# First phase of a three-phase vision tower: who writes the normalised tokens, and when

## Chip, cores and metric

The kernel runs on one core of one Trainium2 chip. The metric is the device time of one execution in microseconds (us); medians of several runs are compared.

## What is computed

The input holds 8 sequences of 1024 tokens with 29 features, so 8192 tokens. Only the first layer touches the change:

```python
h = tokens @ W + positions                       # (8, 1024, 128)
xn = (h - mean(h)) / sqrt(var(h) + 1e-5)         # over the 128 features of a token
q, k, v = xn @ W_Q, xn @ W_K, xn @ W_V           # 8 heads of 16
ret = (q k^T / 4 * decay, causal) v              # no softmax
normed = group_norm(ret) * gn_weight + gn_bias   # a head is a group
h = h + silu(xn @ W_G + normed) @ W_O
```

After that come a mixture of 6 experts (a gelu network of width 512, one expert per token), an attention over each sequence whose softmax runs over the queries, and a second mixture of 16 experts, one per sequence.

## The kernel before

There are three phases, one after the other: the first computes the tokens, the retention layer and the routing of each token to an expert; the second the experts; the third the attention and the last mixture. Each engine has its own instruction list, written out by hand, and the engines meet at semaphores, which only count up. `wait_ge(S[x], k)` stops an engine until counter x has reached k; what stands behind it in that engine's list waits too. `need` is the same wait, left out while its count is zero.

The first phase works on 16 groups of 512 tokens (GROUPS = 16), each of GT = 4 tiles of 128 tokens. Token on the partition, feature along the free dimension: group n of `h` is 128x512. A call of `step(n)` exists for each engine; in it an engine works on several groups at once. In step n:

- group n (`cur`): scores, masking, the product with the values (`pv`) and the carried state, in four parts c = 0 to 3. TensorE (PE) writes scores to `ps_s` (L467), VectorE (DVE) masks them into `prob` (L776), PE multiplies (`pv`, L478 and L483) and prepares the next state (`carry`, L503 and L504), DVE scales it (`carried`, L786).
- group n+1 (`nx1`): projections `query`, `gating`, `keys`, `values`, and `turn_k`, the transposition of the keys (L453), which ScalarE (ACT) copies to `k_out` (L647).
- group n+2 (`nx2`): token embedding `h0` (L403), mean and variance on DVE (`stats`, L762 and L769), the inverse deviation `r1` on ACT (`inverse`, L658 and L661), the product `nm1` = -mean * r1 on DVE (L873), the normalised tokens `xn`, written on GpSimd (POOL) in two passes over 128x512 (L375 times r1, L378 plus nm1), their transposition `turn_x` on PE (L412), and two copies of the result on ACT, `x_hi` and `xnT` (L647).
- group n-1 (`p1`): group norm, the silu (on ACT `e1`, `e2`, `sg`: L721, L723, L726), `act_T` = tc * sg on DVE (L904), and `project_out` on PE (L522), which waits for `act_T` and for `k_out`, since both use the same bank of PSUM.
- group n-2 (`p2`): the residual sum on DVE (L829), routing on DVE (L794 to L807), `places` on PE (L553 to L559), the normalised tokens to be sent on ACT (`send`, L744: four ACTIVATEs of 128x128 with scale and bias), and on POOL the scattering of the rows by indirect DMA (L352).

The order around the change in step n, where all of this exists (n from 2 to 13):

- PE: part 2 of group n (`pv`, `carry`), `scores(n, 3)`, `turn_k(n+1)`, `places(n-2)`, `turn_x(n+2)`, `project_out(n-1)`, part 3 of group n.
- ACT: `kk`, `inverse(n+2)`, `e1`, `e2`, `sg`, `k_out`, `x_hi`, `xnT`, `send`; then the next step with `sq`, `cen`, `xT`, the three copies of the query, and so on.
- DVE: `masked(n, 2)`, the routing of group n-2, `nm1`, `v_pad`, `act_T`, `carried(n, 2)`, `masked(n, 3)`, `rows`.
- POOL: `x_lo` (L361), scatter, `t2` (L370), the two passes of `xn`.

`places` waits for the state that `carried(n, 2)` writes, since both use the bank `ps_j`.

Of the kernel before, what the change touches and what calls it, by code (L numbers as in the profile page):

```python
# [9 lines left out]
ACT = mybir.ActivationFunctionType  # L10
# [7 lines left out]
P = 128  # L18
# [3 lines left out]
GT = 4  # L22
GROUPS = TILES // GT
GN = GT * P
# [59 lines left out]
def need(eng, s, count):  # L84

    if count > 0:
        eng.wait_ge(s, count)
# [83 lines left out]
def phase1(nc, ctx, ph, m, t, cst, out):  # L171

    h, ident, eps = m.h, m.ident, m.eps

    def sb(name, shape, dt=F32):
        return ph.enter_context(nc.sbuf_tensor("p1_" + name, shape, dt))
# [4 lines left out]
    def sem(name):  # L181
        return ctx.enter_context(nc.semaphore("p1_" + name))
# [30 lines left out]
    lv1, r1, nm1 = (sb(n, [P, GT]) for n in ("lv1", "r1", "nm1"))  # L213
    lv2, r2, lv3, r3, nm2 = (sb(n, [P, GT]) for n in ("lv2", "r2", "lv3", "r3", "nm2"))
    xn = sb("xn", [P, GT, P])
# [56 lines left out]
    S = {n: sem(n) for n in names}  # L272
# [7 lines left out]
    def valid(n):  # L280
        return 0 <= n < GROUPS

    def states(n, c):

        return 7 * (n // 2) + min(GT * (n % 2) + c + 1, TPB - 1) if n >= 0 else 0
# [39 lines left out]
    def gpsimd(pool):  # L325
        for i in (0, 1):
            pool.memset(x_sb[i][:, :, F_IN:FT], 0.0)
        pool.memset(w_tok[:, :], 0.0)
        pool.memset(eps[:, :], LN_EPS)
        pool.drain().then_inc(zero_first, 1)  # L330
        for dst in (wgate, v_pad[0], v_pad[1], m.w_r):
            pool.memset(dst[:], 0.0)
        pool.memset(ones_bf[:, :], 1.0)
        pool.memset(m.ones[:, :], 1.0)
        pool.memset(one[:, :], 1.0)
        pool.memset(eps_2[:, :], LN_EPS * LN_EPS)
        pool.drain().then_inc(zero_done, 1)

        def scatter(u):

            o = u % 2
            need(pool, m.s_scattered[o], 16 * GT * (u // 2))
            pool.tensor_copy(send[o][:, :, P].bitcast(U32), token[:, u * GT:(u + 1) * GT].bitcast(U32)
                             ).then_inc(S["token"], 1)
            pool.wait_ge(S["token"], u + 1)
            pool.sem_inc(passed, 1)
            pool.wait_ge(S["send"], u + 1)
            pool.sem_inc(passed, 1)
            pool.wait_ge(S["row"], 3 * u + 3)
            pool.sem_inc(passed, 1)  # L350
            for c in range(GT):
                pool.indirect_dma_start(  # L352
                    out=m.xs_dram, out_offset=bass.IndirectOffsetOnAxis(ap=row_i[o][:, c:c + 1], axis=0),
                    in_=send[o][:, c, :], in_offset=None).then_inc(m.s_scattered[o], 16)

        def step(n):
            nx2, nx1, p1, p3 = valid(n + 2), valid(n + 1), valid(n - 1), valid(n - 3)
            if nx1:
                pool.wait_ge(S["xnT"], n + 2)
                need(pool, S["k_ps"], n + 1)  # L360
                pool.tensor_tensor(x_lo[:, :], xnT[:, :], x_hi[:, :].bitcast(F32), ALU.subtract).then_inc(S["x_lo"], 1)  # L361
            if n == 3:
                pool.wait_ge(const_done, 16 * N_CONST)
            if p3 and valid(n):
                scatter(n - 3)
            if p1:
                pool.wait_ge(S["t1"], n)
                pool.wait_ge(S["g"], n)
                need(pool, S["tc"], n - 1)
                pool.tensor_tensor(t2[:, :], t1[:, :], gT[(n - 1) % 3][:, :], ALU.add).then_inc(S["t2"], 1)  # L370
            if nx2:
                pool.wait_ge(S["nm1"], n + 3)
                need(pool, S["xnT_ps"], n + 2)
                h_t = h[:, (n + 2) * GN:(n + 3) * GN].rearrange("p (c t) -> p c t", c=GT)
                pool.tensor_tensor(xn[:, :, :], h_t, r1[:, :].unsqueeze(2).to_broadcast([P, GT, P]),  # L375
                                   ALU.mult).then_inc(S["xn"], 1)
                pool.wait_ge(S["xn"], 2 * (n + 2) + 1)
                pool.tensor_tensor(xn[:, :, :], xn[:, :, :], nm1[:, :].unsqueeze(2).to_broadcast([P, GT, P]),  # L378
                                   ALU.add).then_inc(S["xn"], 1)
            if p3 and not valid(n):  # L380
                scatter(n - 3)

        for n in range(-2, GROUPS + 3):
            step(n)

    def tensor(pe):
# [19 lines left out]

        def turn_x(n):

            pe.wait_ge(S["xn"], 2 * n + 2)
            need(pe, S["v_pad"], n)  # L410
            for c in range(GT):
                mm = pe.transpose(ps_m[0][:, c * P:(c + 1) * P], xn[:, c, :], ident[:, :])  # L412
            mm.then_inc(S["xnT_ps"], 1)
# [150 lines left out]
        def step(n):  # L564
# [42 lines left out]
            if nx2:  # L607
                turn_x(n + 2)
# [27 lines left out]
    def scalar(act):  # L636
# [9 lines left out]
        def copy(dst, src, s):  # L646
            act.activation(dst, src, ACT.Copy).then_inc(S[s], 1)  # L647
# [7 lines left out]
        def inverse(n):  # L655

            act.wait_ge(S["st1"], 2 * (n + 1))
            act.activation(lv1[:, :], mv1[:, :, 1], ACT.Ln, bias=eps[:, 0:1]).then_inc(S["r1"], 1)  # L658
            act.wait_ge(S["r1"], 2 * n + 1)
            need(act, S["xn"], 2 * n)  # L660
            act.activation(r1[:, :], lv1[:, :], ACT.Exp, scale=-0.5).then_inc(S["r1"], 1)  # L661

        def step(n):
            nx2, nx1, p1, p2 = (valid(n + k) for k in (2, 1, -1, -2))
            if p1:
                act.wait_ge(S["pv"], 4 * n)
                need(act, S["var_ps"], n - 1)
# [14 lines left out]
            if n == -1:  # L682
                inverse(1)
# [32 lines left out]
                copy(kk[(n + 1) % 2][:, :], ps_m[1][:, :], "k")  # L716
            if nx2 and n != -1:
                inverse(n + 2)
            if p1:
                act.wait_ge(S["tc"], n)  # L720
                act.activation(e1[:, :], tc[:, :], ACT.Exp, scale=-1.0).then_inc(S["sig"], 1)  # L721
                act.wait_ge(S["sig"], 3 * n - 2)
                act.activation(e2[:, :], e1[:, :], ACT.Ln, bias=one[:, 0:1]).then_inc(S["sig"], 1)  # L723
                act.wait_ge(S["sig"], 3 * n - 1)
                need(act, S["act_T"], n - 1)
                act.activation(sg[:, :], e2[:, :], ACT.Exp, scale=-1.0).then_inc(S["sig"], 1)  # L726
            if nx1:
                act.wait_ge(S["kT_ps"], n + 2)
                need(act, S["st_ps"], states(n - 1, 3))
                copy(k_out[(n + 1) % 2][:, :, :], ps_m[1][:, :].rearrange("p (c d) -> p c d", c=GT), "k_out")  # L730
# [8 lines left out]
            if p2:  # L739
                act.wait_ge(S["nm2"], n - 1)  # L740
                need(act, m.s_scattered[n % 2], 16 * GT * ((n - 2) // 2))
                for c in range(GT):
                    i = (n - 2) * GT + c
                    ins = act.activation(send[n % 2][:, c, 0:P], h[:, i * P:(i + 1) * P], ACT.Identity,  # L744
                                         scale=r3[:, c:c + 1], bias=nm2[:, c:c + 1])
                ins.then_inc(S["send"], 1)

        for n in range(-2, GROUPS + 3):
            step(n)
# [190 lines left out]

    phase = Shared()
    phase.sync, phase.gpsimd, phase.tensor, phase.scalar, phase.vector = sync, gpsimd, tensor, scalar, vector
    m.n_tables = 10
    m.S1 = S
# [809 lines left out]
```

## Time and profile before

| | |
|---|---|
| median of 3 runs | 795.38 us (794.53 to 796.01) |
| the profiled execution's own time | 794.94 us |
| its span in the trace | 793.1 us |
| busy: PE, DVE, ACT, POOL | 686.8, 507.5, 382.6, 312.5 us |
| first phase | the first 330 us or so of the span |

Busy times are averages over three different phases; the first phase has to be read by itself. Its steps repeat in pairs, since a sequence is two groups. All times of rows below are microseconds from the start of the span.

### The profile page before, as it was taken

Reading aid. Unit: us, or ns where it says so; the run is one execution under the profiler, and the core shown is the slowest. Engines: PE = TensorE matmul, PEld = TensorE weight load, DVE = VectorE, ACT = ScalarE, POOL = GpSimd, SP = SyncE. Lnnn points to the kernel's source line nnn. Section 1 sums busy time; section 2 is a strip of 40 time slices with the busy share of each in tenths; the row PEclk is TensorE's granted clock in tenths of the full one; section 3 lists DMA queues with packets and bytes.
Section 4 is the critical chain, followed back from the end, with each engine's and each line's share of the span. In section 5 each row is a group of like instructions: output and inputs, shape, how many; then the busy total and the mean of one; then the engine's idle time right before and its main releaser. Section 6 shows DMA issues by size and latency. Waiting matters only on the chain.

```text
span 793.1 us, 15142 instructions
## 1 busy us (share of the span) xinstructions
PE 686.8 (87%) x5080; PEld 505.1 (64%) x5080; DVE 507.5 (64%) x1474; ACT 382.6 (48%) x788; POOL 312.5 (39%) x341
## 2 busy tenths in 40 slices
PE   2889999999999998359999993899999999999983
PEld 1556666666666666359999991566656666565652
DVE  3367777777777776555565545667767686776633
ACT  2455666666666665433444333344343443534332
POOL 3132454545444442516665662416052442603010
PEclk9999999999999999669999997999999999999997
DMA  8200000000000000045222213000101010000001
GB/s 228 79 5 5 18 18 18 20 22 24 21 18 16 15 15 15 32 114 155 92 80 77 80 56 93 28 26 1 54 0 54 1 53 27 0 27 2 26 15 39
DMA packets 51027, 33.15 MB, mean 42 GB/s; under 512 B 14468, under 2 KB 47480, under 8 KB 50712
## 3 DMA queue, kind: packets, MB, share of 16 engines
q1 hardware_dynamic: 45372, 22.35, 10.5%
q0 software_dynamic: 4416, 9.09, 3.2%
q10 hardware_dynamic: 1164, 0.76, 0.4%
q8 instruction: 42, 0.69, 0.4%
q14 instruction: 33, 0.27, 0.1%
HBM read 18.90 MB, written 14.72 MB: 42 GB/s over the span
## 4 chain that ended last, share of the span: by engine, by line
PE 63%; DVE 18%; issue 7%; POOL 5%; ACT 4%; DMA 2%; SPq 0%; POOLq 0%; DVEq 0%; ACTq 0%
PE p_ps_a L1382 10%; PE ps_y L1084 8%; PE p_ps_r L478 4%; PE p_ps_s L467 3%; DVE p_prob L776 3%; PE ps_h L1074 2%; PE ps_h L1075 2%; PE p_ps_r L483 2%; DVE p_top_n L1573 2%; PE ps_h L1076 2%; POOL p_xn L378 2%; PE p_ps_s L1370 2%; PE p_ps_s L1372 2%; PE p_ps_s L1371 2%; PE p_ps_m L522 2%
## 5 line engine op out<-in xcount | busy, mean ns | idle before, releaser
L1502 ACT ACTIVATE p_prob<-p_ps_s,p_top_n 128x1024 f32<-128x1024 f32 x64 | 71.4, 1116 | 148.8 <-PE p_ps_a L1382 89.8
L1382 PE MATMUL p_ps_a<-p_prob,p_xs 128*128 128x512 f32 x256 | 123.0, 604 | 13.0 <-DVE p_xs L1581 13.0
L1573 DVE TENSOR_REDUCE p_top_n<-p_ps_s 128x1 f32<-128x1024 f32 x64 | 77.9, 1217 | 36.6 <-PE p_ps_s L1372 36.6
L1047 POOL DMA_INDIRECT yt_dram<-y_sb,to x74 | 72.2, 976 | 54.1 <-DVE y_sb L1177 38.2
L776 DVE TENSOR_TENSOR p_prob<-p_ps_s,p_causal 128x1024 f32<-128x1024 f32 x64 | 78.0, 1218 | 13.2 <-PE p_ps_s L467 13.2
L352 POOL DMA_INDIRECT xs_dram<-p_send,p_row_i x64 | 62.9, 983 | 40.0 <-ACT p_send L744 18.8
L1382 PEld LDWEIGHTS p_ps_a<-p_prob,p_xs 128*128 128x128 f32 x256 | 45.3, 191 | 52.3 <-issue 42.8
L1084 PE MATMUL ps_y<-w,hid 128*128 x592 | 71.8, 275 | 0.0
L1370 PE MATMUL p_ps_s<-p_x_hi,p_k_hi 128*128 128x512 f32 x128 | 68.0, 531 | 2.7 <-DVE p_k_lo L1587 1.5
L1084 PEld LDWEIGHTS ps_y<-w,hid 128*128 128x128 f32 x592 | 69.0, 192 | 0.0
L1328 POOL TENSOR_TENSOR p_xn<-h,p_rs 128x512 f32<-128x512 f32 x14 | 14.3, 1041 | 127.1 <-DVE p_nm L1594 127.1
L1112 ACT ACTIVATE hid<-ps_h 128x1024 f32<-128x1024 f32 x37 | 37.9, 1023 | 41.5 <-PE ps_h L1076 41.5
L478 PE MATMUL p_ps_r<-p_prob,p_v_pad 128*32 128x128 f32 x1024 | 41.2, 279 | 10.7 <-DVE p_prob L776 10.7
L1371 PE MATMUL p_ps_s<-p_x_lo,p_k_hi 128*128 128x512 f32 x128 | 50.4, 394 | 0.0
L1372 PE MATMUL p_ps_s<-p_x_hi,p_k_lo 128*128 128x512 f32 x128 | 50.4, 393 | 0.0
L467 PE MATMUL p_ps_s<-p_q,p_kk 32*128 32x256 f32 x512 | 45.7, 426 | 0.3 <-DVE p_wgate L899 0.3
L1074 PE MATMUL ps_h<-x_hi,w_hi 128*128 128x256 f32 x148 | 45.7, 309 | 0.1
L478 PEld LDWEIGHTS p_ps_r<-p_prob,p_v_pad 128*32 128x32 f32 x1024 | 24.1, 109 | 33.1 <-DVE p_prob L776 13.6
L1177 DVE COPY y_sb<-ps_y 128x256 f32<-128x256 f32 x37 | 15.7, 425 | 45.9 <-PE ps_y L1084 45.9
L375 POOL TENSOR_TENSOR p_xn<-h,p_r 128x512 f32<-128x512 f32 x16 | 16.7, 1042 | 69.1 <-DVE p_nm L873 69.0
L1075 PE MATMUL ps_h<-x_lo,w_hi 128*128 128x256 f32 x148 | 42.7, 289 | 0.0
L1076 PE MATMUL ps_h<-x_hi,w_lo 128*128 128x256 f32 x148 | 42.1, 285 | 0.0
(235 smaller groups left out, 1622.6 us busy)
## 6 DMA issues: line engine op xcount, KB each, us to landing
xe<-xs_dram SPq DMA_DIRECT2D x37, 129.0 KB, 2.2
out<-p_o_sb SPq DMA_DIRECT2D x16, 256.0 KB, 2.3
back<-yt_dram SPq DMA_DIRECT2D x7, 512.0 KB, 4.0
w<-in_L_ffn_w SPq DMA_DIRECT2D x12, 256.0 KB, 5.0
yt_dram<-y_sb,to POOLq DMA_INDIRECT x74
xs_dram<-p_send,p_row_i POOLq DMA_INDIRECT x64, 2.4
we<-in_L_ffn_We SPq DMA_DIRECT2D x4, 256.0 KB, 2.9
be<-in_L_ffn_be SPq DMA_DIRECT2D x1, 1024.0 KB, 5.2
```

Of the source, the lines that this page charges most:

```text
L352: pool.indirect_dma_start(out=m.xs_dram, out_offset=bass.IndirectOffsetOnAxis(ap=row_i[o][:, c:c + 1], axis=0), in_=send[o][:, c, :], in_o ...
L467: mm = pe.matmul(ps_s[:, p, 0:2 * P], kk[g][rows, cs], q2[g][rows, :, cs], start=True, stop=True)
L478: mm = pe.matmul(ps_r[32 * pr:32 * pr + 32, c * P:(c + 1) * P], v_pad[g][:, c, pr, 2 * r:2 * r + 2, :], prob[c % 2][:, 2 * pr + r, :], sta ...
L776: dve.tensor_tensor(prob[c % 2][:, :, :].rearrange("p (a r) t -> p a (r t)", r=2), ps_s[:, :, 0:2 * P], causal[:, :, :].rearrange("p (a r) ...
L1047: pool.indirect_dma_start(out=m.yt_dram, in_=y_sb[(j - 1) % NY][:, s, :], in_offset=None, out_offset=bass.IndirectOffsetOnAxis(ap=to[(j - ...
L1084: mm = pe.matmul(ps_y[o][:, s * P:(s + 1) * P], hid[o][:, k, s * P:(s + 1) * P], m.w2[:, bass.ds(off + k * P, P)], start=(k == 0), stop=(k ...
L1370: pe.matmul(s, k_hi[g][:, ks], hi, start=True, stop=False)
L1371: pe.matmul(s, k_hi[g][:, ks], lo, start=False, stop=False)
L1372: mm = pe.matmul(s, k_lo[g][:, ks], hi, start=False, stop=True)
L1382: mm = pe.matmul(half(ps_a, hf), xs[kt % 2][:, :], half(prob[kt % 2], hf), start=(kt == 0), stop=(kt == TPB - 1))
L1502: act.activation(prob[kt % 2][:, :], ps_s[kt % 2][:, :], ACT.Exp, bias=top_n[:, kt:kt + 1], accum_out=sum_s[:, kt:kt + 1]).then_inc(S["exp ...
L1573: dve.tensor_reduce(top_n[:, kt:kt + 1], ps_s[kt % 2][:, :], AXX, ALU.max, negate=True).then_inc(S["top"], 1)
```

## The change

The two POOL passes over `xn` go. ACT gets a function `normal(n)`, which writes the same tile in four ACTIVATEs of 128x128, with `r1` as scale and `nm1` as bias for each token, and counts `xn` up once a group instead of twice. In steps 0 to 13 it stands in ACT's list behind `sg` and ahead of `k_out`; in the steps -2 and -1, which fill the pipeline, behind `kk` and `inverse`.

```diff
@@ POOL, step(n)
-            if nx2:
-                pool.wait_ge(S["nm1"], n + 3)
-                need(pool, S["xnT_ps"], n + 2)
-                h_t = h[:, (n + 2) * GN:(n + 3) * GN].rearrange("p (c t) -> p c t", c=GT)
-                pool.tensor_tensor(xn[:, :, :], h_t, r1[:, :].unsqueeze(2).to_broadcast([P, GT, P]),
-                                   ALU.mult).then_inc(S["xn"], 1)
-                pool.wait_ge(S["xn"], 2 * (n + 2) + 1)
-                pool.tensor_tensor(xn[:, :, :], xn[:, :, :], nm1[:, :].unsqueeze(2).to_broadcast([P, GT, P]),
-                                   ALU.add).then_inc(S["xn"], 1)
@@ PE, turn_x(n)
-            pe.wait_ge(S["xn"], 2 * n + 2)
+            pe.wait_ge(S["xn"], n + 1)
@@ ACT, inverse(n)
-            need(act, S["xn"], 2 * n)
+            need(act, S["nm1"], n)
@@ ACT, new
+        def normal(n):
+
+            act.wait_ge(S["nm1"], n + 1)
+            need(act, S["xnT_ps"], n)
+            for c in range(GT):
+                i = n * GT + c
+                ins = act.activation(xn[:, c, :], h[:, i * P:(i + 1) * P], ACT.Identity,
+                                     scale=r1[:, c:c + 1], bias=nm1[:, c:c + 1])
+            ins.then_inc(S["xn"], 1)
@@ ACT, step(n)
             if nx2 and n != -1:
                 inverse(n + 2)
+            if nx2 and n < 0:
+                normal(n + 2)
             if p1:
...
                 act.activation(sg[:, :], e2[:, :], ACT.Exp, scale=-1.0).then_inc(S["sig"], 1)
+            if nx2 and cur:
+                normal(n + 2)
             if nx1:
                 act.wait_ge(S["kT_ps"], n + 2)
```

## Rows read from the trace of the kernel before

**Rows 1.** Busy time of each engine in two stretches: one pair of steps; the second phase's start.

```profile
core 0: us, PE busy (x) PEld busy (x) DVE busy (x) ACT busy (x) POOL busy (x), PEclk, DMA share, GB/s
119.56:156.37 36.81, 34.06 (x363) 23.87 (x360) 27.40 (x83) 24.49 (x55) 17.97 (x18) 1.00 0.07 19
...
345.00:355.00 10.00, 9.09 (x52) 8.33 (x53) 3.93 (x9) 3.29 (x6) 0.37 (x2) 0.64 0.48 117
```

**Rows 2.** Chain that ended last, one step: start, length, what.

```profile
150.03 0.17 DVE p_nm L873
...
150.27 1.04 POOL p_xn L375
...
151.38 1.38 POOL p_xn L378
```

**Rows 3.** PE in time order, the same step: start, length, instructions [idle before <-releaser].

```profile
149.22 0.65 PE L478 MATMUL p_ps_r<-p_prob,p_v_pad 128*32 128x128 f32 x16 [0.53 <-DVE p_prob L776]
...
151.30 0.66 PE L453 MATMUL p_ps_m<-ident,p_kk 128*128 128x128 f32 x4
152.16 0.38 PE L553 MATMUL p_ps_j<-next_row,ident 128*128 128x30 f32 x2 [0.20 <-issue]
...
152.80 0.66 PE L412 MATMUL p_ps_m<-ident,p_xn 128*128 128x128 f32 x4 [0.17 <-POOL p_xn L378]
153.30 1.06 PE L522 MATMUL p_ps_m<-p_wo,p_act_T 128*128 128x128 f32 x8
```

**Rows 4.** PE in time order, the transposition of h in two steps that follow each other.

```profile
123.78 0.63 PE L533 MATMUL p_ps_j<-ident,h 128*128 128x128 f32 x4 [0.25 <-issue]
...
141.97 0.63 PE L533 MATMUL p_ps_j<-ident,h 128*128 128x128 f32 x4 [0.70 <-issue]
```

**Rows 5.** PE in time order, step n = 2.

```profile
78.55 0.38 PE L553 MATMUL p_ps_j<-next_row,ident 128*128 128x30 f32 x2 [0.25 <-DVE p_state L786]
```

**Rows 6.** ACT in time order, the step of rows 3.

```profile
149.59 0.63 ACT L726 ACTIVATE p_sg<-p_e 128x512 f32<-128x512 f32 x1
151.99 0.60 ACT L647 ACTIVATE p_k_out<-p_ps_m 128x512 f32<-128x512 f32 x1 [1.77 <-PE p_ps_m L453]
...
154.47 1.64 ACT L744 ACTIVATE p_send<-h,p_nm,p_r 128x128 f32<-128x128 f32 x4
156.01 0.58 ACT L668 ACTIVATE p_sq<-p_ps_r 128x512 f32<-128x512 f32 x1
```

**Rows 7.** DVE in time order, the step of rows 3.

```profile
150.70 1.15 DVE L904 TENSOR_TENSOR p_act_T<-p_tc,p_sg 128x512 f32<-128x512 f32 x1
151.78 0.28 DVE L786 TENSOR_TENSOR p_state<-p_ps_j,p_state_scale 128x128 f32<-128x128 f32 x1
```

**Rows 8.** PE in time order, steps 14 and 15, which have no `turn_x`.

```profile
297.37 0.66 PE L453 MATMUL p_ps_m<-ident,p_kk 128*128 128x128 f32 x4
297.87 0.30 PE L553 MATMUL p_ps_j<-next_row,ident 128*128 128x30 f32 x2
...
298.81 1.13 PE L522 MATMUL p_ps_m<-p_wo,p_act_T 128*128 128x128 f32 x8 [0.53 <-ACT p_k_out L647]
...
312.58 0.41 PE L553 MATMUL p_ps_j<-next_row,ident 128*128 128x30 f32 x2
...
312.95 1.14 PE L522 MATMUL p_ps_m<-p_wo,p_act_T 128*128 128x128 f32 x8
```

**Rows 9.** DVE and ACT in time order, step 14.

```profile
296.16 0.68 DVE L904 TENSOR_TENSOR p_act_T<-p_tc,p_sg 128x512 f32<-128x512 f32 x1
...
298.07 0.60 ACT L647 ACTIVATE p_k_out<-p_ps_m 128x512 f32<-128x512 f32 x1 [2.59 <-PE p_ps_m L453]
```

**Rows 10.** POOL and ACT in time order, while the pipeline is filled.

```profile
14.23 1.09 POOL L375 TENSOR_TENSOR p_xn<-h,p_r 128x512 f32<-128x512 f32 x1 [10.58 <-DVE p_nm L873]
...
15.39 1.04 POOL L378 TENSOR_TENSOR p_xn<-p_xn,p_nm 128x512 f32<-128x512 f32 x1
...
28.20 0.60 ACT L647 ACTIVATE p_k_out<-p_ps_m 128x512 f32<-128x512 f32 x1 [1.79 <-PE p_ps_m L453]
```

More of the change, by code:

```diff
@@ L659, in inverse @@
             act.wait_ge(S["r1"], 2 * n + 1)
-            need(act, S["xn"], 2 * n)
+            need(act, S["nm1"], n)
             act.activation(r1[:, :], lv1[:, :], ACT.Exp, scale=-0.5).then_inc(S["r1"], 1)
+        def normal(n):
[6 more added lines that the diff above has]
+            ins.then_inc(S["xn"], 1)
         def step(n):
-            nx2, nx1, p1, p2 = (valid(n + k) for k in (2, 1, -1, -2))
+            nx2, nx1, cur, p1, p2 = (valid(n + k) for k in (2, 1, 0, -1, -2))
             if p1:
```

## The prediction

> **What bounds the kernel now.** I read the busy times by stretch first. Two steps of the first phase take 36.8 us and PE is busy in 34.06 of them; DVE works 27.4, ACT 24.5, POOL 18.0 [rows 1]. So PE is nearly the bound, and all that an edit on the other engines can win is PE's idle time, plus the little by which PE's instructions overlap better when nothing stops them. Then I read the chain that ended last. It seems to promise more: from `nm1` it runs through both POOL passes, 1.04 and 1.38 us [rows 2], and on to `turn_x`, in every step from 2 to 13. But a chain names only the last releaser, not by how much it was last. For that I read PE in time order. In a step PE stops at four places. Two lie elsewhere: 0.53 us ahead of `pv(n, 2)`, for the masked scores [rows 3], and 0.25 or 0.70 us, by turns, ahead of the transposition of `h` [rows 4]. Two touch the change: 0.20 us ahead of `places`, and 0.17 ahead of `turn_x`, for POOL [rows 3]. For two steps 2 x 0.53 + 0.25 + 0.70 + 2 x (0.20 + 0.17) = 2.75 us, which is what the stretch has idle, so no stop is missed. The 0.20 is labelled issue; in step 2 the same gap is put down to DVE's state [rows 5], for which `places` does wait.
>
> **The passes leave POOL.** 1.04 + 1.38 us a group [rows 2], 16 groups, some 38 us. POOL isn't the bound, so that alone is worth nothing.
>
> **They arrive on ACT.** The nearest row is almost the same work: four ACTIVATEs of 128x128 with scale and bias (`send`) take 1.64 us together [rows 6]. Is there room? `sg` ends at 149.59 + 0.63 = 150.22 [rows 6], `nm1` is there at 150.03 + 0.17 = 150.20 [rows 2], and ACT then waits until 151.99, 1.77 us, for the keys [rows 6]. `normal` would run from 150.23 to 151.87, 0.12 ahead of `k_out`. So `k_out`, first in the queue behind it, isn't late, and neither are `x_hi`, `xnT` and `send`. Both ends of the slot follow from the same masked scores, so it doesn't drift. This cover is thin: past 151.99 each further us of `normal` delays `k_out`, for which `project_out` waits.
>
> **turn_x.** Its data would be ready at 151.87 + 0.05 = 151.92 (POOL ends at 151.38 + 1.38 = 152.76 and PE starts at 152.80; I round the distance up) instead of 152.80 [rows 2, 3]. PE can't use all of that: at 151.92 it isn't through `places` yet.
>
> **places, by way of DVE.** `act_T` takes 1.15 us beside the POOL passes [rows 7]; in step 14, without POOL beside it, the same instruction takes 0.68 [rows 9]. It starts at 150.70, and POOL's first pass ends at 151.31. I take 0.68, between the ends 0.68 and 1.15, since the row without POOL has the same shape. Then it ends at 151.38; `carried(n, 2)`, which now starts at 151.78 [rows 7], starts at about 151.31, and the state is there for PE at about 151.69. PE itself comes later: `turn_k` starts at 151.30 [rows 3] and, unhindered, `places` follows 0.50 behind (297.37 to 297.87) [rows 8], so at 151.80, not 152.16.
> The Trainium skill bears on that choice ("SBUF — State Buffer", section "Who interferes with whom"): a DVE instruction with two SBUF inputs and a GpSimd instruction that reads SBUF exclude each other for a whole instruction, in order of their start. By that rule the whole 0.47 us is POOL's and goes with it, 0.57 us a step in the reckoning below; if `act_T` were long for a reason of its own, `places` would stay where it is and a step would win 0.17. This trace has the lengths 1.15 and 0.68, which fit the rule.
>
> **How far a step shrinks.** `places` at 151.80, `turn_x` at most 0.37 behind (312.58 to 312.95) [rows 8], at 152.17: past 151.92, so `xn` no longer decides. `project_out` is 0.50 behind `turn_x` [rows 3]: 152.67. But it needs `k_out` too, which ends at 151.99 + 0.60 = 152.59 [rows 6], and PE starts 0.14 after such an end (298.07 + 0.60 = 298.67 to 298.81) [rows 8, 9]: 152.73. Against 153.30 that is 0.57 us a step. That it exceeds the 0.37 us idle is no slip: a matmul's end in the trace lies 0.16 us behind the point where the next may start (297.37 + 0.66 = 298.03, against 297.87) [rows 8], and this overlap comes back where a stop goes.
> What is late next is `k_out`, behind `turn_k`, a path that the change doesn't shorten. `x_hi` starts with the end of `turn_x`, 0.63 us earlier, and ACT works from there through `send` to `sq` without a stop [rows 6], so its list moves by more than PE's 0.57 and holds nothing back. Steps with this pattern: n = 2 to 13, twelve; 12 x 0.57 = 6.8 us.
>
> **Steps 0 and 1** have no routing, so `nm1` comes several DVE instructions earlier and there is no `places`. I count nothing; with the same win they could add 1.1.
>
> **Filling the pipeline.** For group 0 POOL starts at 14.23 and is done at 16.43 [rows 10]; `normal` from 14.23 on would be done at 15.87. Group 1's `normal` stands between `kk` and `k_out`, where ACT has 1.79 us idle [rows 10] for 1.64, so no loss. Together 0.5, between 0 and 0.6.
>
> **The sum.** 6.8 + 0.5 = 7.3 us off 794.94, the profiled execution's own time (span 793.1 and 1.8 around it), makes 787.6. The median of the runs is 0.44 above it, so I expect a median of 788.1 us. The later phases should only start earlier. One risk is in that: the second phase begins with PE's granted clock at 0.5 (1.2 GHz) and regains 2.4 GHz within the stretch from 345 to 355, where the mean is 0.64 [rows 1]; 2 us more or less at the low level are 1 us of work. That is most of the likeliest case's own range, 786.8 to 789.6.
>
> **Rivals.**
> *Only a part closes* (20%). With `act_T` still long, `places` stays at 152.16 and only 0.17 us goes: 12 x 0.17 + 0.5 = 2.5, a median of 792.9. If both gaps close without the overlap, 12 x 0.37 + 0.5 = 4.9, 790.4. Against it: the 0.68 us without POOL.
> *The chain means what it says* (4%). `xn` is ready 0.88 us earlier, and if PE followed, 12 x 0.88 + 0.6 = 11.2 us, 784.2. Against it: `k_out` and PE's own order.
> *The win is given back at PE's other stops* (7%): the 0.53 us ahead of `pv(n, 2)` grows by what is won. It would if DVE were the bound; the median is then 794.9, by the start's 0.5. Against it: DVE has 9.4 us idle in 36.8 [rows 1].
> *ACT becomes the late engine* (5%), the one on the other side. `k_out` is queued behind `normal`. Once `normal` ends later than 152.56 (2.33 us in place of 1.64), `project_out` starts after 153.30 and a step loses; for more than 1.6 us in all it takes 0.18 us a step (12 x 0.18 less the start's 0.5), a `normal` of 2.51 us. At 3.3 us, twice `send`'s price, a step loses 0.97, less 0.5 in all 11 us, 806.5. For it: a slack of only 0.12 us. Against it: `send` keeps 1.64 us beside other engines' work.
>
> **How the numbers follow.** The likeliest case has 64%; with the partial and the literal one faster has 0.88. 0.2%, 1.6 us, is about what a measurement of this kernel can tell from no change; same 0.07, slower 0.05. The range starts at 786.2, short of the literal case, and ends at 793.0, behind the partial ones.
>
> **What would show it.** Right: two steps take about 35.7 us; `act_T` 0.68; no stop of PE ahead of `places` and `turn_x`, and one under 0.1 us ahead of `project_out`, for `k_out`; ACT's 1.77 us ahead of `k_out` down to about 0.1; four ACTIVATEs in 1.64. Wrong: `act_T` still at 1.15; `k_out` starting later than 0.03 us behind `turn_k`'s end; over 0.6 us ahead of `pv(n, 2)`; a second phase over 1 us longer or shorter than it was.

## The result and the profile after

The changed kernel takes 788.25 us (median of 4 runs, 787.66 to 789.12) against 795.35 us before (4 runs, 794.53 to 796.01). The ratio is 0.9912, with an interval of 0.9895 to 0.9929: 7.1 us less. Two later sets gave 0.9910 (0.9896 to 0.9925) and 0.9925 (0.9914 to 0.9937). The profiled execution took 789.12 us, its span is 787.3.

Line numbers moved by up to 9: `turn_x` is L403 now, `project_out` L513, `k_out` L638, `send` L749, `act_T` L909, `carried` L791, and `normal` is L660. First the whole page's busy times of the changed kernel: engine, busy us, share, instructions.

```profile
PE 685.4 (87%) x5080; PEld 504.8 (64%) x5080; DVE 500.4 (64%) x1474; ACT 409.5 (52%) x852; POOL 274.8 (35%) x309
```

POOL lost 37.7 us, ACT gained 26.9, and DVE, whose instructions are the same ones, lost 7.1. Of these 7.1 us, 5.6 are `act_T` (16 x 1034 ns before, 16 x 682 ns now); 1.7 are two preparations of weights at the start, which ran beside POOL's passes over group 0 (a CAST of 128x128, 1.06 us, now 0.22, and a TENSOR_TENSOR of 128x128, 1.15 us, now 0.29), and 0.6 came back on `nm1`. `act_T`'s own summary (count, duration in ns: least, median, most) in the changed kernel:

```profile
L909 DVE TENSOR_TENSOR p_act_T<-p_tc,p_sg x16: 679/680/692, 58.7 to 317.4; 128x512 f32<-128x512 f32 x16
```

None of the 16 is long any more. Now the step that answers to [rows 3], [rows 6] and [rows 7], in the changed kernel; it lies 2.16 us earlier. PE in time order:

```profile
147.06 0.64 PE L469 MATMUL p_ps_r<-p_prob,p_v_pad 128*32 128x128 f32 x16 [0.53 <-DVE p_prob L781]
...
149.14 0.66 PE L444 MATMUL p_ps_m<-ident,p_kk 128*128 128x128 f32 x4
149.64 0.30 PE L544 MATMUL p_ps_j<-next_row,ident 128*128 128x30 f32 x2
...
149.91 0.64 PE L403 MATMUL p_ps_m<-ident,p_xn 128*128 128x128 f32 x4
150.58 1.13 PE L513 MATMUL p_ps_m<-p_wo,p_act_T 128*128 128x128 f32 x8
151.64 0.64 PE L469 MATMUL p_ps_r<-p_prob,p_v_pad 128*32 128x128 f32 x16
```

ACT and, below it, DVE:

```profile
147.44 0.63 ACT L729 ACTIVATE p_sg<-p_e 128x512 f32<-128x512 f32 x1
148.07 1.65 ACT L660 ACTIVATE p_xn<-h,p_nm,p_r 128x128 f32<-128x128 f32 x4
149.84 0.60 ACT L638 ACTIVATE p_k_out<-p_ps_m 128x512 f32<-128x512 f32 x1
150.58 0.60 ACT L638 ACTIVATE p_x_hi<-p_ps_m 128x512 fp32r<-128x512 f32 x1
```

```profile
148.55 0.68 DVE L909 TENSOR_TENSOR p_act_T<-p_tc,p_sg 128x512 f32<-128x512 f32 x1
149.15 0.28 DVE L791 TENSOR_TENSOR p_state<-p_ps_j,p_state_scale 128x128 f32<-128x128 f32 x1
```

What to see: both stops of PE, 0.20 us ahead of `places` and 0.17 ahead of `turn_x`, are gone; the 0.53 us ahead of `pv(n, 2)` is unchanged. The new stop, for `k_out`, is hard to see: only 0.03 us idle ahead of `project_out` (149.91 + 0.64 = 150.55, to 150.58), but it starts 0.67 us behind `turn_x` where it was 0.50 before. `project_out` starts 3.52 us behind `pv(n, 2)`; before it was 153.30 - 149.22 = 4.08. `k_out` starts 0.04 us behind the end of `turn_k`, with `normal` done 0.12 ahead of it.

To measure steps free of what happens at the start and between phases, I use one mark in all runs, the `logits` matmuls of step 2 and of the last step. First and last of 16, PE in time order, before the change:

```profile
72.98 1.13 PE L542 MATMUL p_ps_j<-p_wgate,p_hT 128*128 128x96 f32 x8
...
330.12 2.02 PE L542 MATMUL p_ps_j<-p_wgate,p_hT 128*128 128x96 f32 x8 [1.79 <-ACT p_hT L647]
```

and after it:

```profile
72.82 1.13 PE L533 MATMUL p_ps_j<-p_wgate,p_hT 128*128 128x96 f32 x8
...
323.93 2.02 PE L533 MATMUL p_ps_j<-p_wgate,p_hT 128*128 128x96 f32 x8 [1.79 <-ACT p_hT L638]
```

A pair of steps in full swing, columns as in [rows 1]:

```profile
108.65:144.48 35.83, 33.75 (x363) 23.77 (x359) 26.46 (x84) 27.93 (x62) 13.12 (x14) 1.00 0.08 20
```

It takes 35.83 us instead of 36.81, and PE is idle in 2.08 of it instead of 2.75: of the 0.98 us won, 0.67 are idle time and 0.31 is matmuls that follow each other more closely.

From the first mark to the last, 257.14 us became 251.11: 6.03 us in twelve steps, 0.50 a step. In the two other profiles of the changed kernel the same distance is 251.09 and 251.23, so this measure scatters by about 0.1 us where whole executions of one set scatter by up to 4 (787.76 to 791.53). I call it "the loop" below.

### The profile page after: what moved, and what is told of

Read it like the earlier page. It is cut to its first block, busy times and chain, and to the rows that moved or that the text cites. A ratio compares the mean times of both kernels' runs of the same rounds, so it can differ in the third digit from the quotient of the medians.

```text
span 787.3 us, 15174 instructions
## 1 busy us (share of the span) xinstructions
PE 685.4 (87%) x5080; PEld 504.8 (64%) x5080; DVE 500.4 (64%) x1474; ACT 409.5 (52%) x852; POOL 274.8 (35%) x309
## 4 chain that ended last, share of the span: by engine, by line
PE 69%; DVE 17%; issue 6%; ACT 4%; DMA 2%; POOL 1%; SPq 0%; DVEq 0%; POOLq 0%; ACTq 0%
PE p_ps_a L1387 10%; PE ps_y L1089 8%; PE p_ps_r L469 5%; PE p_ps_s L458 4%; PE p_ps_r L474 3%; DVE p_prob L781 3%; PE p_ps_m L513 2%; PE ps_h L1079 2%; PE ps_h L1080 2%; DVE p_top_n L1578 2%; PE ps_h L1081 2%; PE p_ps_s L1375 2%; PE p_ps_s L1377 2%; PE p_ps_s L1376 2%; PE p_ps_f L1452 2%
## 5 line engine op out<-in xcount | busy, mean ns | idle before, releaser
L361 POOL TENSOR_TENSOR p_x_lo<-p_xnT,p_x_hi 128x512 fp32r<-128x512 f32 x16 | 20.4, 1277 | 135.9 <-ACT p_xnT L638 135.9
```

## Experiments

### Each of the two gates by itself

The prediction says that PE is held by two things, `xn` from POOL and the state that `act_T` delays because POOL reads SBUF beside it. Four kernels make a square: before (both late), after (both early), and two with one of each.

**Early xn, slow act_T.** The changed kernel, and POOL makes its passes as well, into a tile nobody reads (operands shortened here; ACT also waits for these passes before it writes the next `r1`):

```diff
+            if nx2:
+                pool.wait_ge(S["nm1"], n + 3)
+                pool.tensor_tensor(xd[:, :, :], h_t, r1[...], ALU.mult).then_inc(S["xd"], 1)
+                pool.wait_ge(S["xd"], 2 * (n + 2) + 1)
+                pool.tensor_tensor(xd[:, :, :], xd[:, :, :], nm1[...], ALU.add).then_inc(S["xd"], 1)
```

> The changed kernel, and POOL makes its two passes over the same tokens as well, into a tile that nobody reads. So xn comes early from ACT, but POOL again reads SBUF beside act_T. Theory (two gates, xn and the state by way of act_T): act_T is back at about 1.15 us, the state is 0.47 us later, places starts where it did before, turn_x follows it 0.27 to 0.37 us behind without waiting for xn; a step wins 0.27 to 0.37 us of the 0.50 that the change brought, and with the start's 0.6 the time is about 790.9 us (790.2 to 791.8). Rival A (only the late xn mattered, POOL's port plays no part): 788.3, as the changed kernel. Rival B (act_T is everything): about 794.8.

790.97 us (5 runs), ratio 0.9944 (0.9931 to 0.9957); the loop takes 253.27, so 3.87 us of the 6.03 are left, 0.32 a step. PE in time order, one step of it:

```profile
149.37 0.66 PE L453 MATMUL p_ps_m<-ident,p_kk 128*128 128x128 f32 x4
150.24 0.38 PE L553 MATMUL p_ps_j<-next_row,ident 128*128 128x30 f32 x2 [0.20 <-issue]
150.58 0.64 PE L412 MATMUL p_ps_m<-ident,p_xn 128*128 128x128 f32 x4
151.05 1.06 PE L522 MATMUL p_ps_m<-p_wo,p_act_T 128*128 128x128 f32 x8
```

and `act_T`'s summary:

```profile
L919 DVE TENSOR_TENSOR p_act_T<-p_tc,p_sg x16: 681/1147/1153, 58.2 to 319.0; 128x512 f32<-128x512 f32 x16
```

The stop ahead of `places` is back and so is the long `act_T`, though nobody waits for POOL's result. So the 0.47 us of `act_T` are POOL's presence, not its lateness (POOL's first pass runs here from 148.34 to 149.38, `act_T` from 148.78 to 149.93). `turn_x` no longer stops for `xn` and follows 0.34 us behind `places`, not 0.64.

**Early state, late xn.** The kernel before with `carried(n, 2)` moved ahead of `act_T` in DVE's list, so that the state doesn't wait for `act_T`:

```diff
+            if cur:
+                carried(n, 2)
             if p1:
                 dve.wait_ge(S["sig"], 3 * n)
...
                 dve.tensor_tensor(act_T[:, :], tc[:, :], sg[:, :], ALU.mult).then_inc(S["act_T"], 1)
-            if cur:
-                carried(n, 2)
```

> The kernel before with one exchange on DVE: carried(n, 2) ahead of act_T. So the state comes early, but xn still late from POOL. Theory (two gates): places starts about 0.36 us earlier, turn_x then waits about 0.5 us for POOL and starts where it did: no change, 795.4 (within 0.8). Rival B (the state is the gate): 0.36 us in each of 12 steps, 4.3 us, 791.0.

796.2 us (11 runs), ratio 1.0002 (0.9993 to 1.0011), and the loop 257.14, the same to the hundredth. PE, one step:

```profile
151.47 0.66 PE L453 MATMUL p_ps_m<-ident,p_kk 128*128 128x128 f32 x4
151.96 0.30 PE L553 MATMUL p_ps_j<-next_row,ident 128*128 128x30 f32 x2
152.98 0.66 PE L412 MATMUL p_ps_m<-ident,p_xn 128*128 128x128 f32 x4 [0.61 <-POOL p_xn L378]
```

`places` is 0.49 us behind `turn_k` instead of 0.86, and all of it turns up as a longer wait for POOL. So the state alone is worth nothing, `xn` alone 0.32 us a step, both 0.50.

This kernel says one thing more on `act_T`, which stands behind `carried` here and so starts 0.70 us behind the start of POOL's first pass instead of 0.43. DVE and POOL, the same step:

```profile
151.14 0.89 DVE L906 TENSOR_TENSOR p_act_T<-p_tc,p_sg 128x512 f32<-128x512 f32 x1
```

```profile
150.44 1.04 POOL L375 TENSOR_TENSOR p_xn<-h,p_r 128x512 f32<-128x512 f32 x1 [3.84 <-DVE p_nm L873]
```

It takes 0.89 us instead of 1.15, and its end lies 0.55 us behind the end of POOL's first pass (151.48 to 152.03). Before the change that distance was 0.54 (151.31 to 151.85), in the shadow kernel 0.55 (149.38 to 149.93). So its length depends on when it starts; its end follows the end of the pass.

### The room ahead of k_out

In the changed kernel `normal` gets more ACTIVATEs of the same kind for the groups from 2 on, into a spare tile; one in the first kernel, three in the second:

```diff
+            for c in range(1 if n >= 2 else 0):      # 3 in the other kernel
+                i = n * GT + c
+                ins = act.activation(xd[:, c, :], h[:, i * P:(i + 1) * P], ACT.Identity,
+                                     scale=r1[:, c:c + 1], bias=nm1[:, c:c + 1])
             ins.then_inc(S["xn"], 1)
```

> The changed kernel with a fifth ACTIVATE of the same size in normal for the groups from 2 on, into a tile that nobody reads: 0.39 us more on ACT ahead of k_out. Theory (k_out is late next, with 0.12 us of slack and 0.1 us of overlap of ACT's instructions): k_out starts 0.16 us later, project_out too, 12 x 0.16 = 1.9 us, 790.2 (789.3 to 791.5). Rival (ACT has room, 8 us idle in a pair of steps): no change, 788.3. Rival (no slack at all): 12 x 0.39 = 4.6 us, 792.9.

> The same with three more ACTIVATEs, 1.16 us more. Theory: k_out starts 0.93 us later, 12 x 0.93 = 11.2 us, 799.4 (797.5 to 801.0), slower than the kernel before: the side that the fourth rival of the prediction described. Rival (ACT has room): 788.3. Rival (no slack): 12 x 1.16 = 13.9 us, 802.2.

With five: 790.56 us (6 runs), ratio 0.9941 (0.9929 to 0.9953), the loop 252.99, 1.88 us more than after the change where 1.9 was expected. With seven: 800.83 us (5 runs), ratio 1.0067 (1.0054 to 1.0080), the loop 262.17, 11.06 more where 11.2 was expected. ACT with seven:

```profile
151.69 1.65 ACT L661 ACTIVATE p_xn<-h,p_nm,p_r 128x128 f32<-128x128 f32 x4
153.24 1.25 ACT L665 ACTIVATE p_xd<-h,p_nm,p_r 128x128 f32<-128x128 f32 x3
154.40 0.58 ACT L639 ACTIVATE p_k_out<-p_ps_m 128x512 f32<-128x512 f32 x1
```

`k_out` stands directly behind them. `xn` is counted up by the last of the additional ACTIVATEs, so `turn_x` is late here too. But `project_out` starts 0.14 us behind `k_out`'s end (154.98 to 155.12), as in the prediction, and `turn_x`, at 154.55, would have let it start at 155.05. So `k_out` decides, by 0.07 us; with five it is the same 0.07. ACT is idle for 7.9 of 35.8 us in a pair of steps of the changed kernel, and yet 1.16 us more of work in this place costs 0.92 us a step. The room that counts is between two particular ends, that of `sg` and that of `turn_k`.

### The same work behind k_out

```diff
-            if nx2 and cur:
-                normal(n + 2)
             if nx1:
                 act.wait_ge(S["kT_ps"], n + 2)
...
+            if nx2 and cur:
+                normal(n + 2)
```

> The changed kernel with normal behind k_out in ACT's list instead of ahead of it, in the steps from 0 on. Theory: xn is then ready 0.5 + 1.64 us after k_out's start, at 154.13 in the times of the step of rows 3, and turn_x starts at 154.2 instead of 152.80, project_out 0.5 behind; 1.4 us a step lost against the kernel before, in 12 steps 16.6, in steps 0 and 1 some 1.5 each, less 0.6 of the start: about 814 us (808 to 818). Rival (the order on ACT is of no weight as long as the work leaves POOL): 788.3.

825.74 us (4 runs), ratio 1.0377 (1.0362 to 1.0392): slower by 30 us, and above the expected range. The place of `turn_x` came as expected. PE in two steps that follow each other:

```profile
123.81 0.30 PE L544 MATMUL p_ps_j<-next_row,ident 128*128 128x30 f32 x2
...
126.19 1.12 PE L403 MATMUL p_ps_m<-ident,p_xn 128*128 128x128 f32 x4 [1.97 <-ACT p_xn L660]
127.10 1.91 PE L513 MATMUL p_ps_m<-p_wo,p_act_T 128*128 128x128 f32 x8
...
147.59 0.66 PE L403 MATMUL p_ps_m<-ident,p_xn 128*128 128x128 f32 x4 [1.97 <-ACT p_xn L660]
148.08 1.06 PE L513 MATMUL p_ps_m<-p_wo,p_act_T 128*128 128x128 f32 x8
```

In both, PE stands still for 1.97 us and `turn_x` starts 4.95 or 4.96 us behind `pv(n, 2)` (121.24 and 142.63), which was 3.58 before: 1.37 us, as expected. But in every other step PE then works at half rate. The stretches right behind the two stops (columns as in [rows 1]):

```profile
126.10:129.60 3.50, 3.41 (x28) 3.01 (x28) 0.55 (x1) 2.29 (x7) 1.09 (x1) 0.55 0.00 0
...
147.50:149.70 2.20, 2.11 (x29) 1.80 (x29) 0.53 (x1) 1.45 (x5) 0.26 (x1) 1.00 0.00 0
```

The granted clock is 0.55, so mostly 1.2 GHz, behind the first and 1.00 behind the second. Successive steps take 21.4 and 19.55 us; without the clock I estimate 18.64 + 1.37 = 20.0 and 18.2 + 1.37 = 19.6, from the steps before the change. The clock thus costs 1.4 us in each of the six steps n = 2, 4, ... 12, some 8 us, the larger part of what the expectation missed. Step 1 has slow matmuls too (`turn_x` 0.87, `project_out` 1.92 us). Why it is always the same steps, no run shows.

### The start by itself

Groups 0 and 1 on POOL as before, all others on ACT:

```diff
@@ POOL, step(n), behind t2
+            if nx2 and n < 0:
...                                   # the two passes as before
@@ ACT, step(n)
-            if nx2 and n < 0:
-                normal(n + 2)
```

> The changed kernel with groups 0 and 1 normalised on POOL, as before the change; all others on ACT. It measures the start by itself. Theory: from the embedding of group 0 on PE to the first scores 21.25 us, as in the kernel before, against 20.70 in the changed one, so 0.55 us more than the changed kernel in the same set, about 788.8. Rival (the start's gain is given back by the time the steps run in full): the same as the changed kernel.

789.58 us (5 runs), ratio 0.9926 (0.9913 to 0.9939), beside 0.9910 (0.9896 to 0.9925) for the changed kernel in the same set. The intervals overlap, so the times alone don't decide; the loop, 251.10, is that of the changed kernel, as it should be. From the embedding of group 0 to its `turn_x` PE needs 8.16 us here (7.80 to 15.96), 8.18 before the change (8.30 to 16.48) and 7.63 after it (8.72 to 16.35): 0.55 us for the start, seen directly. The expected 21.25 us up to the first scores did not come (20.64, 7.80 to 28.44), because PE's matmuls became fast earlier in this execution: `values(0)` takes 1.32 us at 25.05, but 1.91 at 25.57 before the change. That lies behind POOL's part. The granted clock reads 1.00 there in both, although 1.91 us is what a group of eight such matmuls takes at a granted clock of 0.50 in the kernel above (127.10). So the column doesn't tell the level at the start, and why it happens stays open.

### Two attempts at something faster

**DVE: state and mask ahead of the statistics,** for the stops of [rows 4]:

```diff
-            if p2:
-                stats("r2", stat2, mv2, "h1", "st2", n - 2, 4 * (n - 2))
             if cur:
                 carried(n, 0)
                 masked(n, 1)
+            if p2:
+                stats("r2", stat2, mv2, "h1", "st2", n - 2, 4 * (n - 2))
```

> The changed kernel with one exchange on DVE: carried(n, 0) and masked(n, 1) ahead of the statistics of group n-2. It goes for the stops of 0.25 and 0.70 us ahead of the transposition of h, which the change left. Theory (PE's remaining stops are worth their length until the next wait): turn_h starts 0.77 and 0.32 us earlier, but h0 then waits for masked(n, 1), which leaves 0.5 and 0.07 us, 0.57 us in a pair of steps, 4 us in all: about 784.3 (783.0 to 786.5). Rival (ACT, which needs these statistics and gets them 1.8 us later, becomes late and stops values or turn_k): 788.3 or more.

794.72 us (12 runs), ratio 0.9987 (0.9974 to 1.0000): the rival was right that ACT becomes late, though by another door than the one it named. The loop is 258.09 us, 7 more than after the change. The stops ahead of the transposition are gone, but ACT stops over 2 us for the statistics (2.09 and 2.54 us by turns), `hT` is late with them, and `carry(n, 1)`, which needs the bank that `hT` is read from, waits. The first of these rows is a step in full swing, the others the steps that empty the pipeline:

```profile
142.84 0.38 PE L494 MATMUL p_ps_j<-p_state,ident 128*128 128x128 f32 x1 [0.19 <-ACT p_hT L638]
...
287.32 0.49 PE L494 MATMUL p_ps_j<-p_state,ident 128*128 128x128 f32 x2 [1.03 <-ACT p_hT L638]
...
304.92 0.49 PE L494 MATMUL p_ps_j<-p_state,ident 128*128 128x128 f32 x2 [1.60 <-ACT p_hT L638]
```

Most of the 7 us is lost in these last steps. From the `logits` of step 2 to those of step 13 it is 1.9 us in eleven steps, some 0.3 a pair; the next three distances between `logits` lose 0.6, 2.4 and 2.1. And the 2.1 are the clock. Behind the stop of 1.60 us, from 304.90 to 312.40, the granted clock is 0.54, and the next `logits` take 2.02 us where they take 1.13 in the changed kernel (302.86):

```profile
306.74 2.02 PE L533 MATMUL p_ps_j<-p_wgate,p_hT 128*128 128x96 f32 x8
```

From there to `places` it is 5.67 us (to 312.41) instead of 3.54 (302.86 to 306.40), and the way from `places` to the next `logits` is the same in both. The granted clock over the whole of this execution is 0.951. The four others with 0.956 or less take 795.3 to 797.9 us, the three with 0.960 take 792.2 to 793.4. So a part of this kernel's loss comes with the clock; the rest, over 3 us against the changed kernel's 788.87, is there without it.

**PE: turn_k ahead of scores(n, 3),** so that `k_out`, which now sets the step, can start as soon as ACT is free:

```diff
                 carry(n, 2)
-                scores(n, 3)
             if nx1:
                 turn_k(n + 1)
+            if cur:
+                scores(n, 3)
```

> The changed kernel with one exchange on PE: turn_k(n+1) ahead of scores(n, 3). It goes for the stop of PE ahead of project_out, for k_out, which the change brought. Theory (k_out sets the step's length by its start 0.02 us behind turn_k's end): k_out starts as soon as normal ends, about 0.2 us earlier, project_out follows turn_x without a stop and without the 0.08 us that the restart costs: 0.12 to 0.15 us a step, 1.4 to 1.8 us in all, about 786.7 (785.8 to 788.0), a ratio of about 0.989. Rival (masked(n, 3) is now 0.3 us later and holds up the product behind it): no change, or up to 2 us more.

> The changed kernel beside it, as control: 0.991 of the kernel before.

786.28 us (5 runs), ratio 0.9893 (0.9879 to 0.9907); the changed kernel beside it 788.81 (6 runs), 0.9925 (0.9914 to 0.9937). It beats both kernels. The loop takes 247.79 us, 3.3 less than after the change, twice what was expected. PE and, below it, ACT, the step in question:

```profile
146.62 0.39 PE L495 MATMUL p_ps_j<-p_v_pad,p_k_out 128*128 128x128 f32 x2
146.84 0.60 PE L444 MATMUL p_ps_m<-ident,p_kk 128*128 128x128 f32 x4
147.38 0.71 PE L458 MATMUL p_ps_s<-p_q,p_kk 32*128 32x256 f32 x8
148.02 0.41 PE L544 MATMUL p_ps_j<-next_row,ident 128*128 128x30 f32 x2
...
148.87 1.06 PE L513 MATMUL p_ps_m<-p_wo,p_act_T 128*128 128x128 f32 x8
149.85 0.64 PE L469 MATMUL p_ps_r<-p_prob,p_v_pad 128*32 128x128 f32 x16
```

```profile
148.06 0.58 ACT L639 ACTIVATE p_k_out<-p_ps_m 128x512 f32<-128x512 f32 x1
```

`k_out` starts with the end of `normal` now, and `project_out` follows without a stop and hands on after 0.98 us instead of 1.06. From `pv(n, 2)` to `pv(n, 3)` it is 149.85 - 145.50 = 4.35 us, against 4.58 after the change. The account of the 0.23: `project_out` starts 0.48 us behind `turn_x` instead of 0.67, which gives 0.19, and hands on 0.08 sooner; from the last state matmul to `turn_x` the new order takes 148.39 - 146.62 = 1.77 us instead of 149.91 - 148.18 = 1.73, a loss of 0.04. So the stop for `k_out` was worth its whole 0.19, not the 0.04 to 0.07 that the expectation left beside the 0.08. Twelve steps make 2.7 us. The other 0.6 comes from step 14, which has no `turn_x` and in which PE stopped 0.53 us for `k_out`, before the change [rows 8] and after it; that stop is gone too. The rival isn't borne out: `masked(n, 3)` starts 0.37 us later behind `pv(n, 2)` (2.66 instead of 2.29), and `pv(n, 3)` still doesn't wait for it. The changed kernel was also run in the set of the start and the placement:

> The changed kernel once more, beside the kernel before and the other kernels of this set. 0.9912 of the kernel before, as measured (0.990 to 0.993); if the 0.57 us a step of the prediction held in full the ratio would be 0.9908, with the 0.50 us that its trace shows a step, 0.9917: this run alone can't tell these apart.

788.87 us (4 runs), ratio 0.9910 (0.9896 to 0.9925).

## Why the prediction was right

**PE's stops are the budget, not the chain.** Right. The chain promised 0.88 us a step; PE took 0.50. `places` starts 0.50 us behind `turn_k` as forecast, `turn_x` 0.27 behind that (at most 0.37 was said); two steps take 35.83 us (about 35.7); and 3.52 us from `pv(n, 2)` to `project_out` is what the steps of the prediction add up to, 152.73 - 149.22 = 3.51.

**normal takes 1.64 us and ends 0.12 ahead of k_out.** Right: 1.65 and 0.12. The two kernels with more ACTIVATEs show that the slack is real (0.16 us lost for 0.39 added) and what lies past it; the rival of the late ACT engine described that side. It has a step lose once `normal` takes 2.33 us. The loop is 4.15 us shorter than before the change with five ACTIVATEs (2.03 us) and 5.03 longer with seven (2.80 us), and the straight line between them crosses zero at about 2.38: an estimate, no run stands there. One sign of being wrong was met to the letter: `k_out` starts 0.04 us behind `turn_k`'s end, and 0.03 was the limit. But `normal` is done 0.12 us before and can't be the reason; the limit was simply the 0.03 of the kernel before (151.96 to 151.99), with no margin.

**act_T falls from 1.15 to 0.68, and takes the state with it.** Right, and by the shadow kernel the cause is shown: POOL working beside it. The page "SBUF — State Buffer" of the Trainium skill ("Who interferes with whom") names this as mutual exclusion, and the trace agrees: 1.15 us beside POOL's passes, 0.68 without, and an end 0.54 or 0.55 us behind the end of POOL's first pass in three kernels, however early it started.

**0.57 us a step.** The mis-sized term: it measured 0.50. The working was right as far as `project_out` starts, 0.56 us earlier. But it then stands behind a stop of PE, for `k_out`, and hands over to `pv(n, 3)` after 1.06 us (150.58 to 151.64), where right behind `turn_x` it is 0.98 (153.30 to 154.28 before). That the overlap returns where a stop goes was counted; that some is lost where a stop comes wasn't, and the prediction took the length of `project_out` as unchanged. 12 x 0.50 = 6.0 in place of 6.8.

**Steps 0 and 1** were counted at nothing, and won nothing: from the first `turn_x` to the `logits` of step 2 it is 56.50 us before (16.48 to 72.98) and 56.47 after (16.35 to 72.82).

**0.5 us for the start.** 0.55 as measured on PE. In the profiled execution of the changed kernel it hardly shows, since the first input arrived there 0.42 us later than before (PE starts the embedding at 8.72 against 8.30).

**The sum.** 6.0 + 0.55 = 6.6 us by the parts; the medians say 7.1, with an interval of 5.6 to 8.4, so that the median came within 0.15 us of the forecast is luck. The profiled spans differ by 5.8: 6.03 + 0.55, less the 0.42 at the start, and less 0.4 that lie behind the last matmul (from its start to the end of the span 6.96 us before, 7.35 after). The named risk at the second phase is real. From the last `logits` to the first matmul into `ps_y`, the second product of an expert, it takes 22.47 us before, 22.34 after, and in two more executions of the changed kernel 24.17 and 21.93: more than 2 us between executions of one kernel, a third of the effect. The second phase itself, from its first matmul to the last into `ps_y`, takes 126.7 us before and after, but 129.8 and 125.7 in those two. So a second phase over 1 us longer, which the prediction named as a sign of being wrong, proves nothing about the change.

**The partial rival** asked for 0.17 us a step with `act_T` still long. The shadow kernel is that case and gave 0.32: without POOL's stop, `turn_x` follows `places` 0.34 us behind instead of 0.64, so 0.30 goes and not only the 0.17 idle, the same overlap that the prediction had counted elsewhere and left out here.

## What to carry to other kernels

Read what a wait is worth from the stops of the engine that is the bound, and follow each gate to the next one: here freeing either gate alone gave 0 or 0.32 us, both 0.50, and then a third, `k_out`, took over. When work leaves GpSimd, look at what VectorE reads beside it; over a third of this gain (0.50 against 0.32 us a step) came through an instruction that the edit didn't touch. When moving work to an engine with idle time, the room that counts is between the two ends around its new place: 1.65 us fitted, 0.39 more cost 0.16, and the same work one place later cost 37 us against the changed kernel, some 8 of them through the clock.

## What was not expected of the hardware

- `act_T`, a VectorE instruction with two inputs in SBUF, ends 0.54 to 0.55 us behind the end of the GpSimd pass beside it in three kernels, and so takes 1.15 or 0.89 us by when it starts. At the start a CAST of 128x128 on VectorE takes 1.06 us beside a GpSimd pass and 0.22 without.
- A stop of TensorE of 1.97 us, inside steps in which it is otherwise busy, was followed by matmuls at 1.2 GHz in every other step and by none in the others (granted clock 0.55 and 1.00 in the stretches behind). In the kernel with the masks first, a stop of 1.60 us was followed by a stretch with 0.54.
- A stop costs more than its idle time: 0.14 us ahead of `project_out` from ACT's end to the first matmul, and the group of eight matmuls behind it takes 1.06 us instead of 0.98 (from its first start to the next group's). Directly behind `turn_x` the 0.98 stands in the kernel before, in both kernels of the square and with `turn_k` first, the 1.06 wherever PE stopped for `k_out`. But a stop isn't the only reason: in step 15 of the changed kernel, behind `places` and without one, the group takes 1.07 (306.77 to 307.84).
- What follows what sets the distance on TensorE: `turn_k` starts 0.22 us behind the last state matmul, `scores` 0.32. But over the whole group up to `turn_x` the order with `turn_k` first takes 0.04 us more.
- Between the phases, where PE waits for transfers and regains its clock, executions of one kernel differ by over 2 us.
